# A sort whose layout turns work in halves, with constants and edge lists brought in another way

## The edit

The last stage before each turn is done in two halves with their own semaphore counts, and the transposes of a half start when that half is written. The first stage behind each turn is done in halves too (before, that held only behind the turn back), with ScalarE's copy in halves. The last stage before the turn back writes the eight blocks that TensorE reads as contiguous columns, where before a block was every eighth column. A third buffer takes the first stage behind a turn over at the odd levels. The constants are made by GpSimd inside the first block, so the block for them and its barrier are gone, and one constant is no longer made. The first edge list, 125 rows of 3200 bytes for each of two arrays, comes in four transfers (112 and 13 rows of each), the keys through SyncE's queue and the values through ScalarE's; the second list, with 128 rows, still has one transfer for each array.

```diff
+        whole = self.rows // 16 * 16
+        self.parts = [(lo, hi) for lo, hi in ((0, whole), (whole, self.rows)) if lo < hi]
+    def load(self, eng, many, dram):
+        rows = dram.rearrange("(p j) -> p j", p=self.rows)
+        for lo, hi in self.parts:
+            eng.dma_start(many[lo:hi, :], rows[lo:hi, :]).then_inc(self.s_load, 16)
...
+    def exchange_half(self, v, one, two, low, high, s_made):
+        v.tensor_tensor(low, one, two, ALU.min).then_inc(s_made, 1)
+        v.tensor_tensor(high, one, two, ALU.max).then_inc(s_made, 1)
...
-                self.exchange(v, *exchange_views(self.buf[cur], src, self.buf[1 - cur], dst, a, k))
+                if a or k < SHORT:
+                    self.exchange(v, *exchange_views(self.buf[cur], src, self.buf[1 - cur], dst, a, k))
+                else:
+                    for value in range(2):
+                        self.exchange_half(v, *exchange_views(self.buf[cur], src, self.buf[1 - cur], dst, a, k, (8, value)),
+                                           self.s_over)
...
     def high_stages(self, v, k):
-            dst = topped(TURNED, k) if a > LANE_BITS else layout(*cut_bits(k), *kept_bits(k))
...
+        cur = self.third if k % 2 else self.buf[1]
+        v.wait_ge(self.s_over, 4 * n + 4)
+        for value in range(2):
+            one, _, low, high = exchange_views(self.psum, turned, cur, lay, top_cut, d, (middle_cut, value))
+            two = pairs(self.half, value * SLOTS // 4, [list(x) for x in one.ap][1:])
+            v.wait_ge(self.s_turned, 4 * n + 1 + value)
+            v.wait_ge(self.s_half, 4 * n + 1 + value)
             self.exchange(v, one, two, low, high)
...
+        for value in range(2):
+            self.exchange_half(v, *exchange_views(cur, lay, self.buf[1], layout(*kept_bits(k), *cut_bits(k)), LANE_BITS, d,
+                                                  (cut_bits(k)[-1], value)), self.s_back)
...
     def low_stages(self, v, k):
-        for a in range(LANE_BITS - 2, -1, -1):
+        for a in range(LANE_BITS - 2, 0, -1):
...
+        for value in range(2):
+            self.exchange_half(v, *exchange_views(self.buf[1], lay, self.buf[0], lay, 0, d, (cut[1], value)), self.s_over)
...
     def turn_over(self, pe, n):
-        pe.wait_ge(self.s_over, n + 1)
         for at in range(8):
-            e = (at + 4) % 8
-            last = pe.transpose(self.psum[:, e * P:(e + 1) * P], self.buf[0][:, e * P:(e + 1) * P], self.c["ident"][:, :])
+            if at % 4 == 0:
+                pe.wait_ge(self.s_over, n * 4 + (2 + at // 2))
+            e = at % 2 + 2 * (at // 4) + 4 * (at // 2 % 2)
+            last = pe.transpose(self.psum[:, at * P:(at + 1) * P], self.buf[0][:, e * P:(e + 1) * P], self.c["ident"][:, :])
...
     def turn_back(self, pe, n):
-        pe.wait_ge(self.s_back, n + 1)
         for e in range(8):
-            last = pe.transpose(self.psum[:, e * P:(e + 1) * P], pairs(self.buf[1], e, [(8, P)]), self.c["ident"][:, :])
+            if e % 4 == 0:
+                pe.wait_ge(self.s_back, n * 4 + (2 + e // 2))
+            last = pe.transpose(self.psum[:, e * P:(e + 1) * P], self.buf[1][:, e * P:(e + 1) * P], self.c["ident"][:, :])
...
-    with nc.Block() as block:
-        @block.gpsimd
-        def _(g):
-            q = Steps(g, s_made)
...
+def make_constants(g, c, s_made):
+
+    g.memset(c["ones"][:, :], 1.0).then_inc(s_made, 1)
...
-                    order.sync(sp)
+                    order.load_keys(sp)
...
                 def _(g):
+                    make_constants(g, c, s_made)
...
                 def _(a):
+                    order.load_values(a)
...
                 def _(pe):
+                    pe.wait_ge(s_made, 6)
```

More of the change, by code:

```diff
@@ L160, in __init__ @@
         self.half = sb("half", [P, SLOTS // 2])
+        self.third = self.key[:, :].bitcast(F32) if [self.rows, self.cols] == [P, SLOTS] else sb("third", [P, SLOTS])[:, :]
         self.psum = psum
@@ L163, in __init__, with load_keys, load_values @@
         self.s_over, self.s_back, self.s_turned, self.s_half = sem("over"), sem("back"), sem("turned"), sem("half")
[L164 to L168, removed]
+        self.out, self.done, self.sorted = self.buf[0], 0, 4 * (1 + LONG)
+    def load(self, eng, many, dram):
+        rows = dram.rearrange("(p j) -> p j", p=self.rows)
+        for lo, hi in self.parts:
+            eng.dma_start(many[lo:hi, :], rows[lo:hi, :]).then_inc(self.s_load, 16)
+    def load_keys(self, eng):
+        self.load(eng, self.key, self.key_dram)
+    def load_values(self, eng):
+        self.load(eng, self.val, self.val_dram)
     def codes(self, v):
@@ L175, in codes @@
             q.step(v.memset(self.buf[1][:, :], LAST_CODE))
-        v.wait_ge(self.s_load, 32)
+        v.wait_ge(self.s_load, 32 * len(self.parts))
         q.step(v.tensor_scalar(key, key, float((1 << ROW_BITS) - 1), 0.0, ALU.min, ALU.max))
@@ L202, in short_levels @@
             assert cur == 0
-            v.wait_ge(self.s_x, self.done)
-            v.sem_inc(self.s_over, 1)
     def high_stages(self, v, k):
         n = k - SHORT - 1
-        d, cur = k if k < SLOT_BITS else None, None
-        for a in range(k - 1, LANE_BITS - 1, -1):
-            to = (a + LANE_BITS + 1) % 2
-            dst = topped(TURNED, k) if a > LANE_BITS else layout(*cut_bits(k), *kept_bits(k))
[L212 to L220, removed]
+        d, lay = k if k < SLOT_BITS else None, topped(TURNED, k)
@@ new lines, in high_stages @@
+        low_cut, middle_cut, top_cut = cut_bits(k - 1) if n else (7, 8, 9)
+        kept = kept_bits(k - 1) if n else range(10, SLOT_BITS)
+        turned = layout(*kept, low_cut, top_cut, middle_cut)
+        cur = self.third if k % 2 else self.buf[1]
[5 more added lines that the diff above has]
+            v.wait_ge(self.s_half, 4 * n + 1 + value)
@@ L221, in high_stages @@
             self.exchange(v, one, two, low, high)
+        for a in range(k - 2, LANE_BITS, -1):
+            to = self.buf[(a + LANE_BITS + 1) % 2]
+            v.wait_ge(self.s_x, self.done)
+            self.exchange(v, *exchange_views(cur, lay, to, lay, a, d))
             cur = to
         v.wait_ge(self.s_x, self.done)
-        v.sem_inc(self.s_back, 1)
+        for value in range(2):
+            self.exchange_half(v, *exchange_views(cur, lay, self.buf[1], layout(*kept_bits(k), *cut_bits(k)), LANE_BITS, d,
+                                                  (cut_bits(k)[-1], value)), self.s_back)
@@ L226, in low_stages @@
     def low_stages(self, v, k):
         n = k - SHORT - 1
-        d, lay, top = k if k < SLOT_BITS else None, layout(*range(LANE_BITS), *cut_bits(k)), cut_bits(k)[-1]
+        d, lay, cut = k if k < SLOT_BITS else None, layout(*range(LANE_BITS), *cut_bits(k)), cut_bits(k)
+        v.wait_ge(self.s_back, 4 * n + 4)
         for value in range(2):
-            one, _, low, high = exchange_views(self.psum, lay, self.buf[0], lay, LANE_BITS - 1, d, (top, value))
+            one, _, low, high = exchange_views(self.psum, lay, self.buf[0], lay, LANE_BITS - 1, d, (cut[2], value))
@@ L231, in low_stages @@
             v.wait_ge(self.s_turned, 4 * n + 3 + value)
-            v.wait_ge(self.s_half, 3 * n + 2 + value)
+            v.wait_ge(self.s_half, 4 * n + 3 + value)
             self.exchange(v, one, turned_half(self.half, value * SLOTS // 4, one), low, high)
-        for a in range(LANE_BITS - 2, -1, -1):
+        for a in range(LANE_BITS - 2, 0, -1):
             v.wait_ge(self.s_x, self.done)
@@ L237, in low_stages @@
         v.wait_ge(self.s_x, self.done)
-        v.sem_inc(self.s_over, 1)
+        for value in range(2):
+            self.exchange_half(v, *exchange_views(self.buf[1], lay, self.buf[0], lay, 0, d, (cut[1], value)), self.s_over)
+        if k == SLOT_BITS:
+            v.wait_ge(self.s_over, self.sorted)
     def copy_over(self, a, n):
-        a.wait_ge(self.s_turned, n * 4 + 1)
-        a.activation(self.half[:, :], self.psum[:, SLOTS // 2:SLOTS], ACT.Copy).then_inc(self.s_half, 1)
+        for value in range(2):
+            a.wait_ge(self.s_turned, n * 4 + (1 + value))
+            a.activation(self.half[:, value * SLOTS // 4:(value + 1) * SLOTS // 4],
+                         self.psum[:, (2 * value + 1) * SLOTS // 4:(2 * value + 2) * SLOTS // 4], ACT.Copy).then_inc(self.s_half, 1)
     def copy_back(self, a, n):
@@ L454, in __init__ @@
         self.next = tiles.next
-        self.s_sorted, self.sorted = order.s_over, 1 + LONG
+        self.s_sorted, self.sorted = order.s_over, order.sorted
         self.s_blank_next = sems.new(f"{tag}_blank_next")
@@ L2383, in counter, with constants @@
     return lambda per, more: r * per + (first * per + more)
-def make_constants(nc, ctx):
+def constants(nc, ctx):
     def sb(name, s, dt=F32):
         return ctx.enter_context(nc.sbuf_tensor(f"const_{name}", s, dt))
```

(26 more changed lines are left out.)

## The computation

```python
def reference(x, src, dst, ...):
    x = x + gnn(layernorm(x), stack([src, dst]))          # 6250 x 256 nodes, 100,000 edges, 4 heads
    x = x + ffn(layernorm(x)[None], ..., edge_index)[0]   # 131,072 edges, then top-2 of 4 experts
    return x

def gnn(x, edge):                # row, col = edge
    h = (x @ W).reshape(N, H, F)
    e = leaky_relu((a_l * h).sum(-1)[row] + (a_r * h).sum(-1)[col], 0.2)
    ex = exp(e - segment_max(e, row)[row])
    att = ex / segment_sum(ex, row)[row]
    return segment_sum(att[:, :, None] * h[col], row)
```

## Baseline

| | |
|---|---|
| median of 3 runs | 2653.91 us (2652.13 to 2655.37) |
| profiled execution | 2654.01 us, span 2652.3 us |
| granted TensorE clock, mean | 0.829 of full speed |
| VectorE busy | 1942.4 us (73%) |
| TensorE busy | 1803.9 us (68%) |
| GpSimd busy | 1706.8 us (64%) |
| ScalarE busy | 654.5 us (25%) |

### Profiler output for the unedited kernel

How to read it: one execution, slowest core, us unless ns; L and a number is a source line. 1 busy time by engine, 2 the same in 40 slices (tenths; PEclk the granted TensorE clock), 3 DMA queues, 4 the chain that set the end, 5 groups by cost and what they waited for, 6 DMA issues and landing times. The chain is left out here.

```text
span 2652.3 us, 26078 instructions
## 1 busy us (share of the span) xinstructions
PE 1803.9 (68%) x7567; PEld 1395.6 (53%) x7567; DVE 1942.4 (73%) x3764; ACT 654.5 (25%) x1404; POOL 1706.8 (64%) x1760
## 2 busy tenths in 40 slices
PE   3731443356545454666566999999999899999316
PEld 2421112244434343344345778888888788888215
DVE  7788786998868788767676757766776566676338
ACT  6820001123222222132232521111211121211023
POOL 0000577777777777777754777777777777777560
PEclk9865776678777776888787899999999899999658
DMA  5130316567666666576667731222222222221358
GB/s 164 49 30 0 109 28 192 187 215 256 215 206 215 197 215 204 175 244 204 213 210 262 184 87 40 57 48 48 48 48 60 40 54 50 48 48 41 117 221 318
DMA packets 153561, 354.46 MB, mean 134 GB/s; under 512 B 55192, under 2 KB 96014, under 8 KB 143778
## 3 DMA queue, kind: packets, MB, share of 16 engines
q1 hardware_dynamic: 69707, 200.22, 21.2%
q0 software_dynamic: 69056, 120.72, 19.4%
q10 hardware_dynamic: 14714, 32.61, 3.2%
HBM read 180.36 MB, written 172.06 MB: 133 GB/s over the span
## 5 line engine op out<-in xcount | busy, mean ns | idle before, releaser
L620 POOL DMA_INDIRECT at_ring<-table,e_col x744 | 710.2, 955 | 226.7 <-issue 226.7
L2180 POOL DMA_INDIRECT at_ring<-table,at_idx x693 | 680.0, 981 | 211.1 <-issue 210.8
L2272 PE MATMUL at_psS<-at_ring,at_hot 128*128 128x260 f32 x1584 | 440.6, 442 | 93.0 <-DVEq L2378 85.5
L2272 PEld LDWEIGHTS at_psS<-at_ring,at_hot 128*128 128x128 f32 x1584 | 322.1, 219 | 203.0 <-issue 81.0
L1607 PE MATMUL ffn_psH<-xnT,ffn_space 128*128 (+1 forms) x896 | 362.3, 547 | 0.3 <-ACT ffn_space L1674 0.3
L1620 PE MATMUL ffn_psY<-ffn_space 128*128 128x256 f32 x1568 | 356.8, 380 | 0.0
L2294 ACT ACTIVATE at_ring<-at_psS 128x520 f32<-128x520 f32 (+1 forms) x432 | 237.6, 567 | 462.0 <-PE at_psS L2272 462.0
L887 DVE SCALAR_TENSOR_TENSOR pick_prod<-const_iota,pick_tile,pick_rows 128x400 f32<-128x400 f16 x280 | 164.0, 627 | 237.2 <-PE pick_rows L867 228.8
L1620 PEld LDWEIGHTS ffn_psY<-ffn_space 128*128 128x128 f32 x1568 | 298.4, 190 | 53.5 <-issue 13.4
L1607 PEld LDWEIGHTS ffn_psH<-xnT,ffn_space 128*128 128x128 f32 x896 | 268.1, 311 | 47.6 <-issue 1.8
L1674 ACT ACTIVATE ffn_space<-ffn_psH,ffn_b 128x448 f32<-128x448 f32 x224 | 129.7, 630 | 658.5 <-PE ffn_psH L1607 658.4
(11 more groups left out here) (427 smaller groups left out, 2488.4 us busy)
## 6 DMA issues: line engine op xcount, KB each, us to landing
at_sums<-at_ring SPq DMA_DIRECT2D x72, 1452.0 KB, 6.1
products<-ffn_space ACTq DMA_DIRECT2D x28, 512.0 KB
late_space<-products SPq DMA_DIRECT2D x28, 512.0 KB, 10.6
at_ring<-table,e_col POOLq DMA_INDIRECT x843, 2.8
at_sums<-at_ring SPq DMA_DIRECT2D x16, 768.0 KB, 3.3
at_ring<-table,at_idx POOLq DMA_INDIRECT x693, 3.1
products<-ffn_space ACTq DMA_DIRECT2D x28, 384.0 KB
late_space<-products SPq DMA_DIRECT2D x28, 384.0 KB, 13.6
```

The costliest lines, as they stand in the source:

```text
L620: g.indirect_dma_start(self.ring[z][:, k, 0:TW], None, self.table, bass.IndirectOffsetOnAxis(ap=self.runs.col[:, u * U + k:u * U + k + 1], ...
L2180: g.indirect_dma_start(self.ring[z][:, k, 0:self.TW], None, self.table, bass.IndirectOffsetOnAxis(ap=self.idx[:, z, k:k + 1], axis=0)).the ...
L2272: last = pe.matmul(self.psS[at % 2][:, k - lo, 0:TW], self.hot[:, b, k, :], rows[:, b * self.SUB + k, 0:TW], start=True, stop=True)
```

## On the chip

Faster: a run takes 0.97% less time than it did.

The kernel went from 2654.64 to 2627.31 us (medians; ratio 0.9903, 95% interval 0.9889 to 0.9918): 27 us faster, where 16.5 were forecast and 2629 was the lower end of the range. The profiled execution has a span of 2625.7 us and a mean granted clock of 0.833.

A forecast was written before the change was run, and what follows sets the result against it. VectorE's sort bounds the first block, GpSimd's own issue the second. Start 5 us, turns back 8 and turns over 3.5 sum to 16.5 us sooner: 2637 us, range 2629 to 2644.

The forecast's parts named there:

- The start: First block up to VectorE's wait at 90.51 us: ScalarE's chain shifts sooner, a gain of 5 us together.
- the block of constants ahead: Start of the kernel: without this block all queues begin about 3.7 us sooner.
- VectorE cannot keep what the edge list gains by landing faster: First block: at 90.51 us VectorE waits 5.54 us for ScalarE's chain, so only that chain's shift counts.
- one or two for x landing sooner: First block: x lands sooner behind shorter edge transfers, adding one or two us to the 3.7.
- The turns: Turns of the first block's sort: halves gain 8 us in turns back and 3.5 us in turns over.
- a turn back: Last stage's start to first comparison behind the turn: 3.65 us becomes 2.5, a gain of 1.15; eight sum to 8.
- a turn over: Stage, idle time and comparison: 4.7 us becomes 4.15, a gain of 0.55, seven times, put at 3.5 us.
- the last level's turn back: Last level of the sort: it writes no stride before and now reads one, so it gains only 0.3 us.
- the first turn over: First turn of the sort: it lies in VectorE's wait at 90 us, so it is left out of the sum.
- the first levels, with a faster TensorE, give somewhat less: Turns back of the sort's first levels: TensorE is faster there, so each gains somewhat less than 1.15 us.
- The second sort: Second block: GpSimd waits for nothing but its own issue, so whatever this sort saves counts as zero.
- strided halves on both sides of the turns: Sixteen turns: half forms pay the stride, about 0.7 us each; with ScalarE hardly sooner, about 2661 us; slower 0.02.

## Looking back

### Why the prediction was right in its direction and wrong in its size

Main cause. The kernel became 27 us faster because the first sort, which the gathers of the second block wait for, ended 25.1 us sooner (243.6 instead of 268.7 us). With only the new start (constants inside the first block, edge list in four transfers) the sort ended 10.2 us sooner and the kernel took 2642.1 us where the kernel before, run beside it, took 2650.5; with only the new turns it ended 14.5 us sooner and the kernel took 2637.2 beside the same 2650.5. Each part gave more than forecast: 5 and 11.5 us.

The start, forecast 5 us, measured 10.2. The prediction counted 3.7 us for the block of constants ahead, which was right: the first transfer went at 0.81 instead of 4.63 us, and about half of that is the constant no longer made, which had taken 1.93 us. The step that failed is that VectorE cannot keep what the edge list gains by landing faster, since it waits for ScalarE's chain, which was taken to start with x, so that only "one or two for x landing sooner" were added. That term was worth 6.4 us: with each edge array in one transfer of 125 rows, and all else of the change in place, the sort ended 6.4 us later. The keys were then there at 12.36 instead of 6.16 us and x at 15.96 instead of 11.21. VectorE's wait for ScalarE is real (5.54 us before, 5.42 after), but ScalarE's chain has itself waited for VectorE before that. Its first normalised rows of x need factors that VectorE computes at a fixed place between the stages of the sort. VectorE's first instruction on the keys and ScalarE's first normalised rows, before and then in the changed kernel:

```profile
16.17 0.58 DVE L177 TENSOR_SCALAR e_key<-e_key 125x800 int32<-125x800 int32 x1 [10.06 <-DMA e_val<-in_dst]
...
30.26 0.60 ACT L1253 ACTIVATE np_xn<-np_x,np_shift,np_rstd 128x256 f32<-128x256 f32 x1 [2.10 <-DVEq L1319]
```
```profile
6.16 0.58 DVE L187 TENSOR_SCALAR e_key<-e_key 125x800 int32<-125x800 int32 x1 [3.87 <-DMA e_val<-in_dst]
...
20.25 0.60 ACT L1282 ACTIVATE np_xn<-np_x,np_shift,np_rstd 128x256 f32<-128x256 f32 x1 [0.70 <-DVEq L1348]
```

The normalised rows stand 14.09 us behind the keys in the kernel before, in the changed one and in the one with whole arrays, and 14.08 with the list cut at 64, but 9.04 to 10.85 us behind x. So in these kernels ScalarE's chain moved with the keys and not with x: 10.01 us of the 10.45 by which the wait's end moved were there already. In the two kernels in which these rows come later than that behind the keys, the one with the start alone and the one with the constants ahead again, they stand 8.87 us behind x. From this I estimate that before the change x alone could have come 1.6 us later at no cost (30.26 less 19.82 and 8.87), and that x alone coming sooner would have brought nothing up to this point.

The list landed sooner because of the cut. With 64 and 61 rows instead of 112 and 13 the DMA share stood at 0.06 from 12 to 18 us, one engine of sixteen, and the keys came at 22.26 us (one run). In the stretch of 2 to 4 us, first of the changed kernel, then of the one with whole arrays (last columns: PEclk, DMA share, GB/s):

```profile
2.00:4.00 2.00, 0.00 (x0) 0.00 (x0) 0.29 (x1) 1.24 (x1) 1.54 (x6) 1.00 0.88 291
```
```profile
2.00:4.00 2.00, 0.00 (x0) 0.00 (x0) 0.29 (x1) 0.71 (x1) 1.54 (x6) 1.00 0.51 124
```

From 4 to 12 us, once x's transfers are issued too, in steps of 2 us, the share is 0.93 to 1.05 with whole arrays as well, though VectorE still waits for the keys: the low share is seen only while little else is in flight.

The Trainium skill (DMA: Bandwidth & Descriptors, "Why a DMA increments its semaphore by 16") states that a transfer from such a queue is split over the largest number of engines, up to 16, that divides the slowest dimension of both sides. From that I estimate 16 engines for 112 rows, 5 for 125 and 1 for 61. The traces agree for 61 rows (a share of 0.06 is 1 of 16); for 125 rows they show only a low share, 0.51 against 0.88, with the weights' transfers already among it.

The turns, forecast 11.5 us, measured 14.5. A turn here is TensorE's transposing of the tile, once over and once back for each of the levels 10 to 17, together with the stage ahead of it and the comparison behind it. The mechanism was right: in halves, the time from the start of the last stage to the first comparison behind the turn back was forecast 2.5 us and measured 2.49 at level 15. At levels 14 to 16 a turn back gained 1.2 us (forecast 1.15) and a turn over 0.63 (0.55); the last level's turn back gained 0.22 (0.3); the first turn over gained 0.1 (0), hidden by the wait for ScalarE. Added up from the rows, the turns back gained 10.2 us (forecast 8) and the turns over 4.6 (forecast 3.5; the prediction's own 0.55 us taken seven times would be 3.85). The step that failed is "the first levels, with a faster TensorE, give somewhat less". They gave more: the turns back of levels 10, 11 and 13 gained 1.66, 1.82 and 1.82 us, and the turn over of level 13 gained 0.94. The prediction took the first turns to run at the higher clock already; in the kernel before, these did not. The turn back of level 11, TensorE's row of the timeline, before and then after:

```profile
115.43 1.97 PE L262 MATMUL turned<-const_ident,e_spare 128*128 128x128 f32 x8 [2.12 <-DVEq L224]
```
```profile
101.62 1.32 PE L291 MATMUL turned<-const_ident,e_spare 128*128 128x128 f32 x8 [0.64 <-DVE e_spare L202]
```

And the stretch of 90 to 120 us, before and after (the third column from the end is the granted clock):

```profile
90.00:120.00 30.00, 19.64 (x80) 14.28 (x79) 23.83 (x40) 19.66 (x68) 0.55 (x1) 0.75 0.09 32
```
```profile
90.00:120.00 30.00, 21.87 (x101) 14.46 (x100) 27.57 (x58) 26.21 (x93) 0.67 (x1) 0.95 0.15 50
```

The eight transposes took 1.97 us before and 1.32 after, TensorE's idle time ahead of them 2.12 and 0.64 us, and the granted clock of the stretch was 0.75 and 0.95 of 2.4 GHz. Most of this comes with the halves and little with the new start: with the turns alone the same transposes took 1.32 us and the stretch had 0.89, with the start alone 1.76 us and 0.78. What decides the clock in a turn stays open. The idle time ahead of the transposes alone does not: in the turn back of level 10 it was 2.02 us both in the changed kernel and in the one with whole arrays, and the transposes took 1.50 and 1.97 us. From 160 us on the clock is 0.50, the level of 1.2 GHz, in both kernels, and there the gains are as forecast.

The second sort, forecast to give nothing, gave nothing that can be seen: the second block's loop of gathers begins 25.1 us sooner than before and its last gather is 25.0 us sooner. The remaining 1.6 us of the spans' difference lie behind that last gather, where the wait of GpSimd for the next block was 52.3 us before and 49.0 after; in the six kernels with parts of the change it was 50.2 to 52.1, whichever part they had, so I claim nothing for it.

The way to a slower kernel that the prediction named, strided halves on both sides of the turns, did not come about: half instructions took 0.42 us but for two stages: the first behind the turn over of level 10, strided before too (2.08 us against 2.07), and the last ahead of the last turn back (2.00 us instead of 1.30). With the strided layout put back for the turn back, a half instruction took 0.60 us, but the sort ended only 2.1 us later, since TensorE already works on the first half while VectorE writes the second.

### What to carry to other kernels

When one engine waits for another, follow the other's chain back to its own waits before calling a gain absorbed: here VectorE waited 5.5 us for ScalarE, but ScalarE had waited 2.1 us for VectorE at the start, so the cut of the edge list was worth 6.4 us, by way of the keys. Look at the DMA share of the first microseconds; a low share with work waiting can say that the rows do not spread over the engines, but only while little else is in flight: with whole arrays it was 0.51 for 2 us and then near 1. With 112 and 13 rows the keys came at 6.2 us, with 125 at 12.4, with 64 and 61 at 22.3. When two engines hand a tile back and forth, halves save the wait for the first half only, and what a stage costs on the second half is partly hidden.

### What was unexpected of the hardware

Four transfers on two queues were slower than two (keys at 22.26 us against 12.36): cut into 64 and 61 rows, a share of one DMA engine of sixteen (0.06, 24 to 26 GB/s) held the edge list back. And TensorE ran the eight transposes of the turns back of levels 10, 11 and 13 in 1.32 to 1.50 us with the halves, instead of 1.97 before.
